# Six transformer layers with plain float32 weights in place of split ones, stationary FFN weights, and norms by GpSimd powers

## The edit

All weights of the layers are used as they land, in float32, by single matmuls. The ring has 19 raw slots, in place of nine slots of high and raw words. The FFN's input weights become the stationary operand, so that the hidden rows come out already turned, one 128 x 128 block at a time; their biases and those of the LayerNorm are applied per partition when ScalarE and VectorE read the banks, and b2 is one more row of the last W2 chunk. Logarithm, exponential and Newton step of the norms give way to a power of -0.5 on GpSimd; the queries' norm goes into the scale of the softmax's exponential. Scores are eight matmuls with 64 rows each, in place of four with block-diagonal keys. The order of the steps on each engine is new, and the splits are gone from the causal attention's lists too. In the first part, the cross attention's output weights take the slot of the query weights and load once the queries are done.

```diff
-RING = 9
+SLOTS = 19
 AHEAD = 7
...
-    Wo_sb = slot_hi_words[4].rearrange("p (t n) -> p t n", t=KT)
+    Wo_sb = Wq_sb
...
+        sp.wait_ge(q_done, 1)
+        sp.dma_start(Wo_sb, rows_in_tiles(Wo)).then_inc(out_loaded, 16)
...
-        sp.wait_ge(s_done, 2 * PAIRS)
-        sp.dma_start(Wo_sb, rows_in_tiles(Wo)).then_inc(out_loaded, 16)
...
+ATTENTION_PE = (("product", "k0"), ("product", "q0"), ("product", "k1"), ("turn", 0), ("product", "q1"), ("scores", 0),
+    ("product", "v0"), ("turn", 1), ("product", "v1", ("turn_probs", 0), ("scores", 1)), ("values", 0), ("out", 0, 0),
+    ("turn_probs", 1), ("out", 0, 1, ("values", 1)), ("out", 1, 1), ("out", 1, 0))
+FFN_PE = (("gate", 0), ("value", 0), ("gate", 1), ("value", 1), ("gate", 2), ("value", 2), ("out", 0), ("out", 1), ("out", 2))
+ATTENTION_TURNS = ("q0", "k0", "q1", "k1", "p0a", "p0b", "m0a", "m0b", "p1a", "p1b", "m1a", "m1b")
+ATTENTION_ACT = (("rows", 0), ("rows", 1), ("rows", 2), ("keys", 0), ("rows", 3), ("exp", 0, 0), ("exp", 0, 1),
+    ("values", 0), ("keys", 1), ("probs", 0), ("exp", 1, 0), ("values", 1), ("exp", 1, 1), ("probs", 1), ("mix", 1, 0))
+ATTENTION_DVE = (("straight", 0), ("sums", 0), ("floor", 0), ("rotate", 0), ("scale", 0), ("straight", 1), ("sums", 1),
+    ("floor", 1), ("rotate", 1), ("straight", 2), ("sums", 2), ("floor", 2), ("queries", 0), ("rotate", 2), ("scale", 1),
+    ("straight", 3), ("sums", 3), ("floor", 3), ("rotate", 3), ("max", 0, 0), ("negate", 0, 0),
+    ("max", 0, 1), ("negate", 0, 1), ("invert", 0, 0), ("divide", 0, 0), ("invert", 0, 1), ("divide", 0, 1),
+    ("queries", 1), ("probs", 0), ("max", 1, 0), ("negate", 1, 0), ("max", 1, 1), ("negate", 1, 1), ("mix", 0, 0), ("mix", 0, 1),
+    ("invert", 1, 0), ("divide", 1, 0), ("invert", 1, 1), ("divide", 1, 1), ("probs", 1), ("mix", 1, 1))
...
+    words = [slot[1] for slot in ring] + [slot[3] for slot in ring]
+    words += [sb(f"chunk{i}", [P, 2048]) for i in range(SLOTS - len(words))]
+    raw = [t.rearrange("p (t n) -> p t n", t=4) for t in words]
...
-    def split_hi(act, g, half):
-
-        c = g % NCH
-        if half == 0:
-            act.wait_ge(slot_loaded[g % RING], landed(g))
-        if rows_of(c, 2 * half) < P:
-            ins = nc.scalar.copy(piece(hi, g, 2), piece(raw, g, 2))
...
-    def split_lo(eng, ops, g, t, done):
-
-        eng.wait_ge(hi_ready.sem, halves_done(g, t // 2))
-        ops.tensor_tensor(piece(lo, g, t), piece(raw, g, t), piece(hi, g, t).bitcast(F32), ALU.subtract).then_inc(done.sem, 1)
...
+        for g in range(AHEAD, C_W1 + 2):
+            load(g)
+        load_rows()
+        load_scales(1)
+        for g in range(C_W1 + 2, DEPTH * NCH):
+            l, c = divmod(g, NCH)
+            if c == C_WO and l and l + 1 < DEPTH:
+                load_scales(l + 1)
+            load(g)
...
-            def inverse_norms(r):
-
-                act.wait_ge(halves_ready.sem, halves_ready.at(l, r + 1))
-                nc.scalar.activation(lnbuf[:, r % 2], ss[:, r], ACT.Ln,
-                                     scale=-2.0 * LN_SHIFT).then_inc(logs_ready.sem, 1)
-                act.wait_ge(logs_ready.sem, logs_ready.at(l, r + 1))
-                after(act, negmax_ready, l, 0)
-                nc.scalar.activation(rnorm[:, r], lnbuf[:, r % 2], ACT.Exp, bias=half_log[:, 0:1],
-                                     scale=-0.5).then_inc(rnorm_ready.sem, 1)
-
...
+        def inverse_norms(l, r):
+
+            pool.wait_ge(floored.sem, floored.at(l, r + 1))
+            nc.gpsimd.tensor_tensor(rnorm[:, r], ss[:, r], minus_half[:], ALU.pow).then_inc(rnorm_ready.sem, 1)
...
+            pool.wait_ge(stats_ready.sem, stats_ready.at(l, 3))
+            nc.gpsimd.tensor_tensor(rstd[:], steady[:], minus_half[:, 0:1], ALU.pow).then_inc(rstd_ready.sem, 1)
...
+            def scaled_keys(a):
+
+                r = 2 * a
+                dve.wait_ge(rotated.sem, rotated.at(l, r + 1))
+                dve.wait_ge(rnorm_ready.sem, rnorm_ready.at(l, r + 1))
+                rows = krow[:, a].rearrange("p (h d) -> p h d", h=HALF)
+                nc.vector.tensor_tensor(rows, rows, rnorm[:, r].unsqueeze(2).to_broadcast([P, HALF, DH]),
+                                        ALU.mult).then_inc(k_scaled.sem, 1)
 
...
+                dve.wait_ge(rnorm_ready.sem, rnorm_ready.at(l, 2 * a + 2))
+                norms = rnorm[:, 2 * a + 1].rearrange("p (k g) -> p g k", g=2)[:, g]
+                nc.vector.scalar_tensor_tensor(out=negmax[:, a, hs], in0=rowmax[:, hs], scalar=-1.0, in1=norms,
+                                               op0=ALU.mult, op1=ALU.mult).then_inc(negmax_ready.sem, 1)
...
-            def newton_1(r):
-                dve.wait_ge(rnorm_ready.sem, rnorm_ready.at(l, r + 1))
-                nc.vector.tensor_tensor(step_tmp[:, r], rnorm[:, r], rnorm[:, r], ALU.mult).then_inc(newton_square.sem, 1)
-
-            def newton_2(r):
-                dve.wait_ge(newton_square.sem, newton_square.at(l, r + 1))
-                nc.vector.tensor_tensor(step_tmp[:, r], step_tmp[:, r], ss[:, r], ALU.mult).then_inc(newton_factor.sem, 1)
-
-            def newton_3(r):
-                dve.wait_ge(newton_factor.sem, newton_factor.at(l, r + 1))
-                nc.vector.scalar_tensor_tensor(out=rnorm[:, r], in0=step_tmp[:, r], scalar=1.5, in1=rnorm[:, r], op0=ALU.add,
-                                               op1=ALU.mult).then_inc(newton_done.sem, 1)
...
+                nc.vector.tensor_scalar(xn[:, cols], src, meanvar[:, 0:1], rstd[:, 0:1], ALU.subtract, ALU.mult).then_inc(ln_normed.sem, 1)
...
-        def products(dst, cols, high, low, g, high_ready, low_ready, first, last, groups=None, between=lambda: None):
+        def products(dst, cols, lhs, g, lhs_ready, first, last, between=lambda t: None):
 
             count = npieces(g % NCH)
-            chunk_ready(g)
-            groups = groups or [range(count)]
-            for ts in groups:
-                for t in ts:
-                    r = slice(0, rows_of(g % NCH, t))
-                    if t % 2 == 0:
-                        high_ready(t // 2)
-                    nc.tensor.matmul(dst, high(t)[r], hi[g % RING][r, t, cols], start=first and t == 0, stop=False)
-                    nc.tensor.matmul(dst, high(t)[r], lo[g % RING][r, t, cols], start=False, stop=False)
-                if ts[0] == 0:
-                    between()
-                for t in ts:
-                    r = slice(0, rows_of(g % NCH, t))
-                    if t % 2 == 0:
-                        low_ready(t // 2)
-                    ins = nc.tensor.matmul(dst, low(t)[r], hi[g % RING][r, t, cols], start=False, stop=last and t == count - 1)
+            pe.wait_ge(slot_loaded[g % SLOTS], landed(g))
+            for t in range(count):
+                r = slice(0, rows_of(g % NCH, t))
+                between(t)
+                if t % 2 == 0:
+                    lhs_ready(t // 2)
+                ins = nc.tensor.matmul(dst, lhs(t)[r], raw[g % SLOTS][r, t, cols], start=first and t == 0, stop=last and t == count - 1)
             return ins
...
+            def column_half(dst, half, c, lhs, lhs_ready, first, last, ends, **order):
+
+                ins = products(dst[:, 0:256], slice(256 * half, 256 * half + 256), lhs, l * NCH + c, lhs_ready, first, last, **order)
+                if ends:
+                    ins.then_inc(chunk_done.sem, 1)
+                elif last:
+                    ins.then_inc(half_done.sem, 1)
...
-                    if g == 0:
-                        pe.wait_ge(turn_read_dve.sem, turn_read_dve.at(l, TURN_DVE.index(f"q{a}") + 1))
-                        pe.wait_ge(turn_read_act.sem, turn_read_act.at(l, TURN_ACT.index(f"k{a}") + 1))
-                    for h in (2 * g, 2 * g + 1):
-                        ins = nc.tensor.matmul(score[:, 2 * h:2 * h + 2].rearrange("p h t -> p (h t)"), qT[:, h],
-                                               kD[:, h].rearrange("p e t -> p (e t)"), start=False, stop=h % 2 == 1)
...
+                for k in range(4):
+                    n, h = 4 * g + k, 2 * k + g
+                    ins = nc.scalar.activation(prob[:, a, n], score[:, n], ACT.Exp, bias=negmax[:, a, n:n + 1],
+                                               scale=rnorm[:, 2 * a + 1, h:h + 1], accum_out=psums[:, a, n:n + 1])
                 ins.then_inc(probs_ready.sem, 1)
 
             def turned_probs(a):
...
+            def attention_out(a, half, *amid):
+
+                if a == 0 and half == 0:
+                    bank_free(l, "wo")
+                elif a == 0:
+                    pe.wait_ge(v_ready.sem, v_ready.at(l, 2))
+
+                def between(t):
+                    if t == 2:
+                        run(amid, do)
+                    if (a, half, t) == (1, 0, 3):
+                        shift_rows()
+                column_half(out_bank(l, half), half, C_WO + a, lambda t: mixT[:, 4 * a + t],
```

(167 more changed lines are left out.)

461 lines of the change are left out of this document (111 added, 350 removed), and 4 rows, old and new, of the table SPLIT_HI.

## What the kernel has to compute

```python
def reference(x, ctx_512, ...):
    x = x + _L0_xattn_ref(_layernorm(x), ctx_512, ctx_512, ...)   # 16 heads of 32, keys and values from the context
    x = x + _L0_attn_ref(_layernorm(x), ...)                      # causal, 8 heads of 128, latent keys and values
    x = x + _L0_ffn_ref(_layernorm(x), ...)                       # six layers, below
    return x

# _L0_ffn_ref, DEPTH = 6, DIM = 512, HEADS = 16, DIM_HEAD = 64, INNER = 1024, DIM_INNER = 1365
for i in range(DEPTH):
    x = attn_layer(shift_tokens(x), Wqkv[i], q_scale[i], k_scale[i], Wo[i]) + x
    x = ffn_layer(shift_tokens(x), ln_g[i], ln_b[i], W1[i], b1[i], W2[i], b2[i]) + x

def attn_layer(x, Wqkv, qs, ksc, Wo):
    q, k, v = jnp.split(x @ Wqkv, 3, -1)          # then by heads
    q = l2norm(q) * qs
    k = l2norm(k) * ksc
    q = q * cos * scale + rotate_half(q) * sin * scale
    k = k * cos / scale + rotate_half(k) * sin / scale
    out = local_attention(q, k, v)                # windows of 128, causal, softmax of 8 q k^T
    return out @ Wo

def ffn_layer(x, g, bln, W1, b1, W2, b2):
    xn = (x - mu) / jnp.sqrt(var + 1e-05) * g + bln
    a, gate = jnp.split(xn @ W1 + b1, 2, -1)
    return a * jax.nn.gelu(gate, approximate=False) @ W2 + b2
```

## Baseline

| | us |
|---|---|
| time, median of 3 runs (lowest, highest) | 723.89 (721.83, 723.9) |
| time of the profiled execution | 720.04 |
| its span, slowest core (all cores) | 718.2 (707.2 to 718.2) |
| PE busy | 603.9 (84%) |
| DVE busy | 525.7 (73%) |
| POOL busy | 439.9 (61%) |
| ACT busy | 402.3 (56%) |

### One profiled run, no edit

How to read it: one execution, slowest core, us unless ns; L and a number is a source line. 1 busy time by engine, 2 the same in 40 slices (tenths; PEclk the granted TensorE clock), 3 DMA queues, 4 the chain that set the end, 5 groups by cost and what they waited for, 6 DMA issues and landing times.

```text
span 718.2 us, 10836 instructions; the slowest of 8 cores (707.2 to 718.2 us)
## 1 busy us (share of the span) xinstructions
PE 603.9 (84%) x4026; PEld 480.6 (67%) x4026; DVE 525.7 (73%) x759; ACT 402.3 (56%) x760; POOL 439.9 (61%) x343
## 2 busy tenths in 40 slices
PE   8988996998878797788988889878897778986878
PEld 5755684876556587666876668766686656865657
DVE  4587764566568678886789867898678986899683
ACT  4232362445437673566846668456683576845852
POOL 1300000015644797687987779777897778987785
PEclk9999997999899987879878898798998999998899
DMA  7310072134139669933698327973389633995110
GB/s 226 82 59 1 0 194 102 41 102 157 57 65 303 214 190 311 273 100 98 208 307 260 98 98 227 289 259 98 98 263 297 216 98 99 320 306 183 39 40 8
DMA packets 67521, 114.71 MB, mean 160 GB/s; under 512 B 6375, under 2 KB 18217, under 8 KB 67470
## 3 DMA queue, kind: packets, MB, share of 16 engines
q1 hardware_dynamic: 67470, 114.02, 51.3%
HBM read 113.88 MB, written 0.13 MB: 159 GB/s over the span
## 4 chain that ended last, share of the span: by engine, by line
PE 36%; DVE 25%; ACT 6%; issue 4%; DVEq 0%; ACTq 0%
DVE ring_raw_as L1195 10%; PE proj L1732 8%; PE proj L1733 7%; PE proj L1740 6%; PE score L1827 4%; ACT ring_hi L1189 2%; DVE qkv_rows L1528 2%; ACT prob L1357 2%; PE turnb L1812 1%; DVE qkv_rows L1212 1%; DVE rnorm L1541 1%; PE proj L1748 1%; PE score L1740 1%; DVE negmax L1552 1%; DVE prob L1562 1%
## 5 line engine op out<-in xcount | busy, mean ns | idle before, releaser
L1195 POOL TENSOR_TENSOR ring_raw_as<-ring_raw,ring_hi 128x512 fp32r<-128x512 f32 (+2 forms) x249 | 345.5, 1421 | 61.0 <-ACT ring_hi L1189 61.0
L1189 ACT CAST ring_hi<-ring_raw 128x1024 fp32r<-128x1024 f32 (+2 forms) x184 | 174.2, 1000 | 0.3
L1195 DVE TENSOR_TENSOR ring_raw_as<-ring_raw,ring_hi 128x512 fp32r<-128x512 f32 (+3 forms) x125 | 153.5, 1279 | 1.1 <-ACT ring_hi L1189 1.0
L1732 PE MATMUL proj<-ring_hi,xt 128*128 128x512 f32 (+1 forms) x288 | 124.5, 433 | 0.7 <-ACT xt L1309 0.7
L1733 PE MATMUL proj<-ring_raw_as,xt 128*128 128x512 f32 (+1 forms) x288 | 120.4, 419 | 0.0
L298 POOL TENSOR_TENSOR ring_raw_as<-ring_raw,ring_hi 128x1024 fp32r<-128x1024 f32 x9 | 24.4, 2741 | 139.5 <-ACT ring_hi L457 139.5
L1740 PE MATMUL proj<-ring_hi,xt 128*128 128x512 f32 (+1 forms) x288 | 80.3, 399 | 0.3 <-DVE xt L1482 0.3
L1732 PEld LDWEIGHTS proj<-ring_hi,xt 128*128 128x128 f32 x288 | 62.2, 216 | 14.9 <-ACT xt L1309 2.5
L1733 PEld LDWEIGHTS proj<-ring_raw_as,xt 128*128 128x128 f32 x288 | 62.1, 216 | 11.0
L1740 PEld LDWEIGHTS proj<-ring_hi,xt 128*128 128x128 f32 x288 | 56.5, 203 | 10.5 <-DVE xt L1482 0.4
L1357 ACT ACTIVATE prob<-score,negmax 128x128 f32<-128x128 f32 x96 | 34.1, 371 | 25.4 <-DVE negmax L1552 25.4
(11 more groups left out here) (249 smaller groups left out, 1366.3 us busy)
## 6 DMA issues: line engine op xcount, KB each, us to landing
ring_raw<-in_L_ffn_Wqkv_dram SPq DMA_DIRECT2D x36, 1024.0 KB, 7.5
ring_raw<-in_L_ffn_W_dram SPq DMA_DIRECT2D x34, 1024.0 KB, 8.4
ring_raw<-in_L_ffn_Wo_dram SPq DMA_DIRECT2D x12, 1024.0 KB, 12.5
ring_raw<-in_L_ffn_W_dram SPq DMA_DIRECT2D x12, 684.0 KB, 4.6
ring_raw<-in_L_ffn_W_dram SPq DMA_DIRECT2D x5, 512.0 KB
vrow_a<-in_L_attn_wo_dram SPq DMA_DIRECT2D x1, 2048.0 KB, 11.1
ring_raw<-in_ctx_dram SPq DMA_DIRECT2D x3, 512.0 KB, 7.6
gB<-in_L_ffn_ln_g_dram SPq DMA_DIRECT2D x6, 256.0 KB, 9.3
```

Source lines behind the costliest of these rows:

```text
L1189: ins = nc.scalar.copy(hi[g % RING][:, ts, 0:n], raw[g % RING][:, ts, 0:n])
L1195: ops.tensor_tensor(piece(lo, g, t), piece(raw, g, t), piece(hi, g, t).bitcast(F32), ALU.subtract).then_inc(done.sem, 1)
L1732: nc.tensor.matmul(dst, high(t)[r], hi[g % RING][r, t, cols], start=first and t == 0, stop=False)
```

## Measured

The kernel now needs 5.7% less time.

The changed kernel took 680.97 us (median of 4 runs, 680.7 to 681.29) against 722.86 us before (median of 4, 720.09 to 723.9): a ratio of 0.943, 95% interval 0.940 to 0.946. On another chip it took 678.51 against 721.21 us, ratio 0.941 (0.938 to 0.944).

What follows compares the result with a forecast made beforehand. TensorE, busy 72.8 of 86 us in a middle layer, was taken as the limit, held up by splits. Six layers at -6.5 us (-39) and the opening (-7) sum to -46 us: 678 us, range 655 to 702.

Steps and rivals of the forecast that it cites:

- TensorE's work was to grow by 7.2 us: Layers: plain float32 products make TensorE's work per layer at full clock some 62 to 69 us, +7.2 us.
- The scores were to give 1.8 us back: Layers' scores without block-diagonal keys: -1.8 us a layer if their 64-row halves overlap, an estimate.
- Waits were to fall to 7 us a layer: Layers: 7 us of TensorE waits kept for softmax, LayerNorm and the turn of the layer.
- The clock was to cost 4 us a layer: Layers: 4 us kept for clock; waits or time lost at half clock together were 24 us before.
- the forecast's 79.5: Forecast length of a layer in us, 6.5 us less than the 86 before.
- The layers were to give 39 us: All six layers together: -39 us, at -6.5 us each.
- The opening was to give 7 us: Before the layers: the 5.6 us wait for cross attention's output weights and about 1 us of splits go, -7 us.
- The sum, 46 us: Whole kernel: layers -39 us and opening -7 us, giving 678 us.
- The other side: Layers: denser float32 and softmax waits leave the clock near 0.8, 88 us a layer, about 729 us; slower 0.04.

## Looking back

### Why the prediction came true, and where its steps missed

The main cause of the 42 us is that the splitting of the weights left VectorE, ScalarE and GpSimd, and with it the waits of TensorE for them; plain float32 products took most of that back. Of the 35 us on the median core 20.5 lie in the layers; of the 15 ahead of them, 9.1 come from the output weights of the cross attention, which load early. Without the splits alone, three passes kept, the kernel took 623.2 us (ratio 0.865): 15.4 us less in each layer, on the median core. With plain float32 products in place of the three passes that kernel took 696.7 us, 12.2 us a layer more. The changed kernel, at 681.0, differs from it by the opening, which is 14.6 us shorter (183.1 against 197.7); its layers are as long, 82.2 against 82.4 us, as 2.3 us less of idle time and 2.7 us less work are offset by 4.7 us more of lost clock. The two runs without splits multiply other numbers than the reference's, and the lost clock may owe something to that; the idle time, 15.7 us a layer with the splits and 6.5 without, is what shows the cause.

The layer, in us, medians of the cores, so that a row need not add up to the last digit. "Idle" is time with no matmul on TensorE; "clock" is what a lower clock cost while a matmul ran, half of the time at half clock and 0.19 of that at 0.81, from the clock records; "work" is what is left, TensorE's work at full clock:

| | layer | idle | clock | work |
|---|---|---|---|---|
| before | 85.6 | 15.7 | 6.9 | 63.0 |
| before, no splits | 70.2 | 6.5 | 0.3 | 63.3 |
| the same, plain float32 | 82.4 | 8.0 | 0.8 | 73.6 |
| changed | 82.2 | 5.7 | 5.5 | 70.9 |

- *TensorE's work was to grow by 7.2 us, from 62 to 69 us a layer: right, it grew by 7.9, from 63.0 to 70.9.* The prices read from the scores held: 0.86 us for 512 columns of float32 (0.87 was used), 0.23 for a stationary FFN block (0.22). The Trainium skill, page "FP8 and Floating Point Precision", section "TensorE Precision Notes", says that true float32 takes four passes through the array; the trace agrees roughly, with 0.86 us, 3.7 times the 0.23 of one fp32r pass. The scores were to give 1.8 us back if their 64-row halves overlap. They do overlap: the two matmuls of a pair start 6 to 7 ns apart, and the eight of one half take 1.09 us, the time between the starts of these two rows (changed kernel, core 4),

```profile
453.01 1.16 PE L1562 MATMUL score<-keysT,qT 64*128 64x128 f32 x16
454.10 0.70 PE L1495 MATMUL proj<-chunk,xt 128*128 128x512 f32 x1
```

  against four of 0.43 before: 1.3 us a layer, not 1.8.
- *Waits were to fall to 7 us a layer: right, TensorE idles for 5.7.* It idled for 15.7. What is left is the softmax of the first heads, the turn of the heads and LayerNorm.
- *The clock was to cost 4 us a layer: it cost 5.5, in another way.* The time at half clock (1.2 GHz) did fall, from 82 to 15 us over the layers, as the long waits of TensorE went. But a third value, 0.81, took 145 us (median core; 109 to 197 by core) against 54 before, 4.3 of the 5.5 us. A mean of 0.88 in a window hides which of the two it is. How much of it a kernel gets differs from one execution to the next: the changed kernel itself had 56 us of it on another chip, and the kernel before with the early load alone had 0 to 240 us by core. In the profile here it comes back in each layer in stretches of 15 us, most of them in the FFN; the same kernel with nine ring slots had six cores free of it, and these took 659.3 to 664.2 us, a layer of 79.6 us. That this is the forecast's 79.5 is luck: it is 71 us of work and not 69, and under 2 us of clock and not 4. The Trainium skill, page "TensorE: Matmul & The Clock Gate", section "Seeing it yourself", names such a third state, 13/16 of 2.4 GHz, set by a current limit when several cores of a die do dense matmuls, and says that it depends on the data. The trace agrees on the value; the page speaks of a whole die, while in the run with nine slots cores 6 and 7 had 155 us of it, and cores 4 and 5 of the same die, as dense, none. The dense runs without splits had none at all, on other data than the reference's; whether the data did that was not tried, and what brings the 0.81 on stays open.
- *The layers were to give 39 us: they gave 20.5.* This is the term that missed most, nearly by half: 3.4 us a layer and not 6.5. Waits and clock together gave 11.4 us where the forecast had 13, since they cost 22.6 us before and not 24; TensorE's work grew by 0.7 us more than forecast; and the forecast's own terms, 13 less 7.2, make 5.8, which it stretched to 6.5 by rounding.
- *The opening was to give 7 us: it gave 15.* The wait of 5.6 us for the cross attention's output weights cost more than itself. With the early load alone the layers began 9.1 us sooner, and with the wait filled by matmuls without use, 2.5 us sooner: behind the wait TensorE had run at 0.5 for some 9 us more. The other 5.8 us are in the causal attention, which lost its splits: from the last output product of the cross attention to the layers core 0 took 40.3 us with the early load alone and 34.0 in the changed kernel. The forecast had 1 us for this. No run took these splits out alone, but the traces show how they held the work up: VectorE from the first scores to the negated maximum, before (core 0),

```profile
172.93 3.04 DVE L298 TENSOR_TENSOR ring_raw_as<-ring_raw,ring_hi 128x1024 fp32r<-128x1024 f32 x1
175.89 0.68 DVE L649 TENSOR_REDUCE rmax<-score_a 128x4 f32<-128x512 f32 x1
176.60 1.59 DVE L651 TENSOR_SCALAR nmax<-rmax 128x4 f32<-128x4 f32 x1
```

and after:

```profile
164.14 0.69 DVE L609 TENSOR_REDUCE rmax<-score_a 128x4 f32<-128x512 f32 x1 [3.24 <-PE score_a L867]
164.87 0.17 DVE L611 TENSOR_SCALAR nmax<-rmax 128x4 f32<-128x4 f32 x1
```

  A split stood ahead of the maximum, and the 0.17 us of the negation were 1.59 while GpSimd split as well.
- *The sum, 46 us, against 42 measured* came out in part by luck, by two misses of opposite sign, 8 us too little for the opening and 18 too much for the layers. These leave 35 us on the median core; the other 7 were not forecast at all: the slowest core moved 3 us nearer to the median core, and the profile that the sum was read from was 3 us faster than the median run.
- *The other side, 729 us by a clock of 0.8 throughout, from denser work and new waits of the softmax:* it did not come. A clock of 0.81 appeared, but in stretches, and the time at half clock fell with the waits; the layers' granted clock was 0.88 to 0.96 on cores 3 and 4.

The deeper ring (19 slots) had no part: with nine slots the changed kernel took 677.0 us, with 19 on the same chip 678.5.

### What to carry to other kernels

Price a swap of three cheap passes for one dear one on both sides: here 15 us a layer went with the splits, out of TensorE's idle time and lost clock, and 12 came back when the products became plain float32. A wait of TensorE costs its length and what runs at half clock behind it, here 9.1 us for a wait of 5.6. When TensorE gets dense on all cores, look at which values its granted clock takes, not at the mean, and keep a term for a clock below the upper level even where no gap is left.

### What the runs showed of the hardware that was not expected

- The granted clock takes a third value, 0.81, in stretches that two neighbouring cores (0 and 1, 2 and 3, and so on) nearly share. It took 0 to 88 us of a core before and 109 to 197 us in the changed kernel, but 35 to 76 us when that kernel ran on another chip, and 0 to 240 us in the kernel before with the early load.
- VectorE and GpSimd slow each other's splits when both work at once: the split of 128x1024 took VectorE 1.23 us with GpSimd idle and 3.04 us beside GpSimd's splits, and one of GpSimd's 2.38 us alone and up to 3.35 us beside VectorE's; an operation of VectorE on 128x4 took 1.59 us in place of 0.17. A maximum over 128x512 took VectorE 0.68 us either way.
- Pairs of float32 matmuls with 64 rows each, on different halves of the rows, start 6 to 7 ns apart and the next pair 105 ns later: eight of 128 columns take 1.09 us where four of 256 columns with all rows take 1.72.
- A power of -0.5 on GpSimd for 128x8 numbers takes 1.64 to 1.93 us, against 0.21 and 0.30 us for the logarithm and the exponential on ScalarE before; it stands in the chain of a layer:

```profile
448.24 1.78 POOL turned_half L1283
...
450.14 3.24 POOL rnorm L1291 x2
...
456.90 0.42 DVE qkv_rows L1360
```

  Two of them stand one behind the other there, 3.2 us, but TensorE's wait ahead of the turn of the heads is only 7.5 us over the six layers of this core, and 6.1 to 16.0 us on the eight cores.
